# A four-layer macaron network in one launch: the routing choice moved into the second half's pass, decay sums as rows, and a re-ordered recurrence

### What is the reference?

```python
for attention, ffn in ((recurrent, quantum_ffn), (head_gla, experts_silu),
                       (window_attention, paired_experts), (channel_gla, experts_gated)):
    x = x + 0.5 * ffn(layernorm(x))
    x = x + attention(layernorm(x))
    x = x + 0.5 * ffn(layernorm(x))
# recurrent: a GRU (r, z, n gates) and a state-space cell, 256 serial steps, mixed by two gates
# head_gla: 4 heads, exp(cumsum(log_sigmoid(gate)) differences) as decay on masked q.k, then values
# window_attention: softmax in windows of 64, 8 heads
# experts_*: each token goes to the best 2 of 8 experts
```

### What was edited?

The choice block between the halves is dropped: the second half's pass (feed-forward, head attention, experts, channel attention) begins with the mean and centring of its own first tile, then runs the choice, with the tile's root, spread and normalisation put into the choice's waits. GpSimd's scatter waits for the slots and the scaled rows.

The head attention sums the logarithmic gates as rows of two parts (high and remainder), and one matmul per head with a selection matrix spreads them. The values' projection is cut in two, both mean squares are taken at once, and their logarithms follow the gate's logarithm.

In the recurrent pass the outputs of the last chunk and the norm of the next change places among the 16 steps, each output has a bank of its own, the variance is taken one block per step, and the two additions into x go from GpSimd to VectorE. The window attention gets ten `keep_clock` matmuls after each pair of windows. x is loaded in two pieces.

```diff
-    def turn(self, pe):
+    def turn(self, pe, norm=None):
...
+        if norm:
+            norm.var(pe, 0)
         tri, one = self.rows.tri16[:, 0:P], self.rows.tri16[:, P:2 * P]
         pe.wait_ge(sg["mask_ready"], 1)
         pe.matmul(self.pfx_ps, tri, m[:, :, :], start=True, stop=False, skip_group_check=True)
         for k in range(1, GC):
             pe.matmul(self.pfx_ps[:, k:GC, :], one, m[:, 0:GC - k, :], start=False, stop=(k == GC - 1),
                       skip_group_check=True)
+        if norm:
+            norm.spread(pe, 0)
         for c in range(GC):
             mm = pe.matmul(self.cnt_ps, one, m[:, c, :], start=(c == 0), stop=(c == GC - 1), skip_group_check=True)
         mm.then_inc(sg["prefix_ready"], 1)
...
         dv.tensor_tensor(self.mask[:, :, :], f1[:, :, :], f2[:, :, :], ALU.add).then_inc(sg["mask_ready"], 1)
+        if norm:
+            norm.root_at_once(dv, 0)
         dv.wait_ge(sg["tanh_ready"], 1)
         dv.tensor_scalar(wts[:, g, 0, :], th[:, :, 0], -0.25, 0.25, ALU.mult, ALU.add)
         dv.tensor_scalar(wts[:, g, 1, :], th[:, :, 0], 0.25, 0.25, ALU.mult, ALU.add)
 
+        if norm:
+            normalise()
         dv.wait_ge(sg["prefix_ready"], 1)
         pos = self.raw
         chain(dv.tensor_tensor(pos[:, :, :], self.pfx_ps,
...
-        dv.tensor_copy(self.rows.slots[:, g, :], slotf[:, :, :].rearrange("p j c -> p (j c)"))
+        dv.tensor_copy(self.rows.slots[:, g, :], slotf[:, :, :].rearrange("p j c -> p (j c)"))\
+            .then_inc(sg["slots_ready"], 1)
...
+def first_choice(sb, spare, sg, banks, psum, moe, rows, x):
+
+
+    def own(name, shape, dt=F32):
+        return sb("r_" + name, shape, dt)
+
+    whole_tiles = spare or [own(f"spare{i}", [P, TILE]) for i in range(6)]
+    sq = [t[:, :].rearrange("p (c d) -> p c d", c=4) for t in whole_tiles[0:2]]
+    rooms = iter([t[:, k * GC * moe.E:(k + 1) * GC * moe.E] for t in whole_tiles[2:6] for k in range(2)])
+    return Choice(own, sg, banks, psum, moe, rows, x, 0, sq, lambda n: next(rooms), 1, 7)
 
...
-                        for t in range(2):
-                            norm.centre(dv, t, tile(t))
-                            norm.root_at_once(dv, t)
-                            norm.normalise(dv, t, [(xn[t][:, :], whole)])
+                        norm.centre(dv, 0, tile(0))
+                        if routing:
+                            routing.choose(dv, norm, lambda: norm.normalise(dv, 0, [(xn[0][:, :], whole)]))
+                        else:
+                            norm.root_at_once(dv, 0)
+                            norm.normalise(dv, 0, [(xn[0][:, :], whole)])
+                        norm.centre(dv, 1, tile(1))
+                        norm.root_at_once(dv, 1)
...
+            def sum_rows(T):
+
+                pe.wait_ge(sg["gk_ready"], T + 1)
+                pe.wait_ge(sg["q_kept"], T + 1)
+                for b in range(BLK // 2):
+                    out = banks[1][0:LOW + H, b * SEQ:(b + 1) * SEQ]
+                    pe.matmul(out, gk[:, 2 * b, :], w["tri"][:, :], start=True, stop=False)
+                    mm = pe.matmul(out[:, P:SEQ], gk[:, 2 * b + 1, :], w["tri"][:, 0:P], start=False, stop=True)
+                mm.then_inc(sg["rows_ready"], 1)
 
...
                 mm.then_inc(sg["cum_ready"], 1)
 
             def spread(T, j):
 
-                if j < 2:
-                    pe.wait_ge(sg["q_kept"], T + 1)
+                if j == 0:
+                    pe.wait_ge(sg["rows_kept"], T + 1)
+                elif j == 1:
                     pe.wait_ge(sg["k_kept"], T + 1)
                 else:
                     pe.wait_ge(sg["decay_ready"], T * PAIRS + j - 1)
-                for c in range(2):
-                    b, h = j // 2, 2 * (j % 2) + c
-                    out = banks[1 + j % 2][:, c * SEQ:(c + 1) * SEQ]
-                    pe.matmul(out, gk[:, 2 * b, h:h + 1].broadcast_to((P, P)), w["tri"][:, :],
-                              start=True, stop=False)
-                    mm = pe.matmul(out[:, P:SEQ], gk[:, 2 * b + 1, h:h + 1].broadcast_to((P, P)),
-                                   w["tri"][:, 0:P], start=False, stop=True)
-                mm.then_inc(sg["exponent_spread"], 1)
+                pe.matmul(banks[1 + j % 2][:, :], pick[:, j, :], rows[:, :], start=True, stop=True)\
+                    .then_inc(sg["exponent_spread"], 1)
 
             def scores(T, j, c):
...
+            def log_mean(T, c):
+                ac.wait_ge(sg["ms_ready"], 2 * T + c + 1)
+                ac.activation(lms[c][:, :], banks[7 - c][:, :], ACT.Ln, bias=ones.eps[:, :]).then_inc(sg["log_ms"], 1)
 
             def root_mean(T, c):
-                ac.wait_ge(sg["ms_ready"], 2 * T + c + 1)
-                ac.activation(lms[:, :], banks[7][:, :], ACT.Ln, bias=ones.eps[:, :]).then_inc(sg["log_ms"], 1)
                 ac.wait_ge(sg["log_ms"], 2 * T + c + 1)
-                ac.activation(rms[c][:, :], lms[:, :], ACT.Exp, scale=-0.5).then_inc(sg["rms_ready"], 1)
+                ac.activation(rms[c][:, :], lms[c][:, :], ACT.Exp, scale=-0.5).then_inc(sg["rms_ready"], 1)
 
             def decay(T, j):
                 ac.wait_ge(sg["decay_ready"], T * PAIRS + j + 1)
...
                     log_gate(T)
-                    keep_g_v(T, p)
+                    if not fresh:
+                        log_mean(T - 1, 0)
+                        log_mean(T - 1, 1)
+                    keep_g(T, p)
+                    keep_v(T, 0)
                     if not fresh:
                         root_mean(T - 1, 0)
...
+            def select_rows():
+
+                dv.memset(gk[:, :, :], 0.0).then_inc(sg["gk_cleared"], 1)
+                for h in range(H):
+                    dv.tensor_tensor(pick[:, h, :], ident[0:LOW + H, h:h + 1].broadcast_to((LOW + H, P)),
+                                     ident[0:LOW + H, LOW + h:LOW + h + 1].broadcast_to((LOW + H, P)), ALU.add)
+                dv.wait_ge(sg["gk_cleared"], 1)
+
...
                 chain(dv.tensor_tensor(lo[:, :, :], lmin[:, :, :], l1[:, :, :], ALU.subtract), T, 2)
-                dv.tensor_scalar(gk[:, :, :], lo[:, :, :], 1.0 / 16.0, None, ALU.mult).then_inc(sg["gk_ready"], 1)
+                dv.tensor_scalar(gk[:, :, LOW:LOW + H], lo[:, :, :], 1.0 / 16.0, None, ALU.mult)
+                dv.tensor_scalar(gk[:, :, 0:H], lo[:, :, :], 1.0 / 16.0, None, ALU.mult).then_inc(sg["gk_ready"], 1)
+
+            def keep_rows(T):
+
+                dv.wait_ge(sg["rows_ready"], T + 1)
+                dv.tensor_copy(rows[:, :], banks[1][0:LOW + H, :]).then_inc(sg["rows_high"], 1)
+                dv.wait_ge(sg["rows_high"], T + 1)
+                cut = slice(LOW, LOW + H)
+                dv.tensor_tensor(rows[cut, :], banks[1][cut, :], rows[cut, :], ALU.subtract)\
+                    .then_inc(sg["rows_kept"], 1)
...
                         values(T, j)
+                        keep_clock(pe, banks[1][:, 0:2 * P], tri16, 10)
...
+            def var_block(c, b):
+                pe.wait_ge(sg["squared"], c + 1)
+                mm = pe.matmul(norm.ps[0:P, b:b + 1], norm.sq[:, b * P:(b + 1) * P], norm.ones[:, 0:1],
+                               start=True, stop=True)
+                if b == norm.blocks - 1:
+                    mm.then_inc(sg["var_ready"], 1)
 
...
                         project_s(0)
                     for t in range(STEPS):
                         step(c, t, p)
-                        if not fresh and t == 0:
+                        if more and t == 0:
                             pe.wait_ge(sg["in_kept"], c + 1)
-                            gate(c - 1, 1 - p, 0)
-                        if not fresh and t == 2:
-                            gate(c - 1, 1 - p, 1)
-                        if not fresh and t == 4:
+                            norm.mean(pe, chunk(c + 1))
+                        if not fresh and t in (1, 2):
+                            gate(c - 1, 1 - p, t - 1)
+                        if more and t in (3, 4, 5, 6):
+                            var_block(c + 1, t - 3)
+                            keep_clock(pe, banks[5 - p][:, 0:2 * P], tri16, 7)
+                        if not fresh and t == 7:
                             state_out(c - 1, 1 - p)
-                        if not fresh and t == 5:
+                        if not fresh and t == 8:
                             input_out(1 - p)
-                        if not fresh and t == 6:
+                        if more and t == 9:
+                            norm.spread(pe, c + 1)
+                        if not fresh and t == 10:
                             hidden_out(c - 1, 1 - p)
-                        if more and t == 7:
-                            if fresh:
-                                pe.wait_ge(sg["in_kept"], 1)
-                            else:
+                        if more and t == 11:
+                            project_in(c + 1, 1 - p)
```

(140 more changed lines are left out.)

231 lines of the change are left out of this document (105 added, 126 removed).

### What does the profiler show before the change?

How to read it: one execution, slowest core, us unless ns; L and a number is a source line. 1 busy time by engine, 2 the same in 40 slices (tenths; PEclk the granted TensorE clock), 3 DMA queues, 4 the chain that set the end, 5 groups by cost and what they waited for, 6 DMA issues and landing times. The chain is left out here.

```text
span 5724.5 us, 77326 instructions
## 1 busy us (share of the span) xinstructions
PE 4735.9 (83%) x22426; PEld 3387.9 (59%) x22426; DVE 3576.2 (62%) x8801; ACT 2492.9 (44%) x4920; POOL 1910.4 (33%) x2122
## 2 busy tenths in 40 slices
PE   6699999877898868699797977877969898868793
PEld 3267777633776646487565644445656676656672
DVE  6744343377675555577676756665768785656683
ACT  4633333255785546588343423322434451121352
POOL 0011111104432414334372422222437444536444
PEclk9877575588999979899898968777979898978896
DMA  9190000001671000177100000000000680000483
GB/s 385 42 309 17 0 0 0 1 0 58 221 258 68 18 8 17 55 259 255 34 20 1 1 1 0 0 0 1 1 9 21 201 269 27 16 10 21 145 282 115
DMA packets 133009, 449.78 MB, mean 79 GB/s; under 512 B 27377, under 2 KB 33521, under 8 KB 114721
## 3 DMA queue, kind: packets, MB, share of 16 engines
q1 hardware_dynamic: 73440, 330.78, 16.9%
q0 software_dynamic: 32768, 67.17, 3.9%
q10 hardware_dynamic: 26496, 48.25, 2.2%
HBM read 307.66 MB, written 176.18 MB: 85 GB/s over the span
## 5 line engine op out<-in xcount | busy, mean ns | idle before, releaser
L289 POOL DMA_INDIRECT dispatched<-rows,slots x512 | 503.9, 984 | 543.4 <-DVE block_table L465 235.8
L2697 POOL TENSOR_TENSOR p_keep<-p_z,p_hist 128x32 f32<-128x32 f32 x256 | 64.4, 252 | 1002.5 <-ACT p_z L2656 1002.5
L2405 POOL TENSOR_TENSOR p_keys<-p_k,k_others 128x512 f32<-128x512 f32 x128 | 142.0, 1146 | 453.3 <-ACT p_k L2347 453.3
L296 POOL DMA_INDIRECT rows<-expert_out,slots x256 | 246.6, 963 | 104.9 <-issue 54.4
L60 PE MATMUL bank<-tri 128*128 128x256 bf16 x1438 | 260.6, 337 | 0.0
L2653 ACT ACTIVATE p_r<-bank,b_r 128x32 f32<-128x32 f32 x256 | 73.5, 287 | 401.0 <-PE bank L2555 401.0
L102 PE MATMUL bank<-x_sb,k_first 128*128 (+1 forms) x224 | 148.0, 748 | 120.1 <-PEq L2796 66.6
L2734 DVE SCALAR_TENSOR_TENSOR p_rh<-bank,k_others,p_r 128x32 f32<-128x32 f32 x256 | 63.6, 249 | 289.9 <-PE bank L2557 226.8
L2555 PEld LDWEIGHTS bank<-p_hist,k_others 128*128 128x128 f32 x512 | 124.9, 280 | 163.8 <-DVE p_hist L2747 115.9
L2306 PEld LDWEIGHTS bank<-p_turned,p_vals 128*128 128x128 f32 x1024 | 171.2, 257 | 65.8 <-ACT p_turned L2358 36.6
L60 PEld LDWEIGHTS bank<-tri 128*128 128x128 bf16 x1438 | 179.3, 133 | 35.6
(11 more groups left out here) (1284 smaller groups left out, 15115.3 us busy)
## 6 DMA issues: line engine op xcount, KB each, us to landing
p2e_wbuf<-weights SPq DMA_DIRECT2D x46, 1026.5 KB, 5.7
p3e_wbuf<-weights SPq DMA_DIRECT2D x46, 1026.5 KB, 5.7
expert_out<-turned_out ACTq DMA_DIRECT2D x184, 256.0 KB
dispatched<-m_w_high SPq DMA_DIRECT2D x36, 1024.0 KB, 27.1
p6e_wbuf<-weights SPq DMA_DIRECT2D x46, 768.0 KB, 5.3
p7e_wbuf<-weights SPq DMA_DIRECT2D x46, 768.0 KB, 5.4
p2e_xin<-dispatched SPq DMA_DIRECT2D x46, 256.0 KB, 6.0
p3e_xin<-dispatched SPq DMA_DIRECT2D x46, 256.0 KB, 5.6
```

The source lines that it names most:

```text
L289: pool.indirect_dma_start(out=self.disp, out_offset=bass.IndirectOffsetOnAxis(ap=self.slots[:, g, at:at + 1], axis=0), in_=self.rows[:, g ...
L296: pool.indirect_dma_start(out=out, out_offset=None, in_=self.ybuf, in_offset=bass.IndirectOffsetOnAxis(ap=self.slots[:, g, at:at + 1], axi ...
L2405: pool.tensor_tensor(keys[n % 4][:, :, :], one, w["head_keys"][:, :, :], ALU.mult)\
```

### How long did it take before?

| What | Value |
|---|---|
| profiled execution | 5726.29 us, span 5724.5 us |
| busy PE / PEld / DVE / ACT / POOL | 83% / 59% / 62% / 44% / 33% of the span |
| p1, about 310 to 1122 us | granted clock 0.50 to 0.76 in stretches of 40 us |
| p3a, 1775 to 2015 us | PE busy 208.36 of 240.00 us, granted clock 0.95 |
| p5, 3245 to 3900 us | PE busy 517.88 of 655.00 us, DVE 412.59, granted clock 0.76 |
| nine `keep_clock` matmuls at 610 us | 2.11 us |
| seams, 1245 to 1298 and 5030 to 5078 us | granted clock 0.68 and 0.64 |

### What was expected?

Three places were taken to decide the time: the recurrent pass (paced by TensorE's clock), seam latency, and head attention's spreads and table loads. Terms -120, -37, -60, -8, -15 gave 5708.8 - 240, about 5465 us, range 5330 to 5590.

### Faster or slower?

Run time went down by 4.9%.

The changed kernel takes 5435.31 us (median of 4 runs, 5417.25 to 5457.69); beside it the kernel before takes 5717.72 us (4 runs, 5694.19 to 5730.66). The ratio is 0.9512, with a 95% interval of 0.9459 to 0.9566. The profiled execution took 5446.61 us, its span 5444.5 us, 280.0 us shorter than the span before.

A forecast was written before the change was run, and what follows sets the result against it.

The forecast's parts named there:

- Recurrent term: Recurrent pass of 256 serial steps: removing the mid-chunk stall behind which the clock fell gives -120 us.
- I count on about half: Recurrent pass: a clock held full throughout would give 585 us, 225 less; about half was counted, -120 us.
- Two reasons given beside it: Recurrent pass: mean and variance move to the chunk's start; variance is cut into four single-block steps with fill beside each.
- Head attention: Head attention tiles: rows and selections replace spreads, batched logarithms remove table loads; 4 us for each of 16 tiles, -60 us.
- Seams: Seam between halves: 11.3 us of pure latency, some 2.5 us stay, so 9 us go, four times: -37 us.
- Load of x: Start of the kernel: the split load of x gives -8 us.
- Window attention: Window attention: fill costs little where TensorE waits, and a clock above 0.76 may return 20 us: -15 us.
- The price of the fill that was feared: Window attention: with the clock at half, the fill costs 64 x 2.1 = 134 us on its path.
- The way to end slower that the forecast named as the strongest: Clock at half in both passes, fill costs 134 us, row latency eats head attention's gain: about 5800 us; slower 0.04.

### Why was the prediction right overall, and wrong in two of its terms?

The forecast was 5465 us, 240 less than before; it became 5435.3. The sum came out well because two terms that were far off stood against each other; that they cancelled so far was luck.

**The main cause of the gain is the recurrent pass, and in it one part of the change: the two 512-wide additions into x left GpSimd for steps in which VectorE has room.** With that edit alone, the kernel before went from 5732.45 to 5487.46 us (ratio 0.9551, 0.9514 to 0.9588), and the recurrent pass from 1102.1 to 871.9 us; the whole change has 873.9 there, and profiles of one and the same recurrence differ by up to 40 us. Undoing that part alone in the changed kernel gave 5732.54 us, no faster than before.

**How it costs so much.** An addition on GpSimd took 1.26 or 1.50 us. Beside it VectorE's 32-wide product in the serial ring took 1.16 or 1.40 us instead of 0.19, TensorE sat idle for 1.03 and 1.23 us, and right behind the granted clock fell to half; all eight falls of the pass before stand within 4 us of such a wait. The two waits themselves come to some 2.3 us in a chunk of 16 steps. The clock costs more: at half, a step took 3.41 us instead of 2.08, since TensorE's own 512-wide matmuls and its filling then fill it. The Trainium skill says, in "SBUF — State Buffer", section "Who interferes with whom", that a VectorE instruction with two inputs in SBUF contends with a GpSimd instruction that reads SBUF, and it calls the shared port pair behind this an exclusive lock; the trace agrees, with 1.16 and 1.40 us for a product of two such tiles that ends with GpSimd's addition, and 191 to 194 ns for all 256 of them once the additions were gone.

**Recurrent term: -120 us forecast, -228.2 measured.** The mechanism was right, the stall in mid-chunk and the clock behind it. The step that failed is "I count on about half": the full clock's worth had been worked out as 225 us, and only half of it was counted. After the change the clock was at 1.00 from 510 to 780 us, with 19 steps in 40 us, and fell three times elsewhere between 310 and 870 us; even so the pass gave 228.2 us, and in a run where the clock stayed at 1.00 from 310 to 830 us it took 841.4 us, 260.7 less than before. Two reasons given beside it carried nothing that shows: with the variance in one step again the changed kernel took 5433.7 us, the same; and the additions alone reached as much in the pass with the norm where it had always stood. "Off GpSimd" was also too short a reason: on VectorE at the old steps 7 and 8, the first of which has the 512-wide centring, the additions left TensorE idle for 0.47 or 0.48 us, the clock went on falling, and the kernel took 5658.4 us.

**Head attention: -60 us forecast, 35 us slower measured.** The step that failed prices the tile by the TensorE and ScalarE time taken out of it (the spreads by broadcast columns, table loads), 4 us for each of 16 tiles. The old spreads did go, but a tile is a chain: from the gate's logits to the first head's values it took 16.28 us before (1878.52 to 1894.80) and 16.22 after (1639.75 to 1655.97). What the spreads gave up, the new links took: sums as rows, a copy and a subtraction of 0.68 us each on VectorE, then the selection, with TensorE idle for 2.65 us at the end. So at full clock a tile kept its length, 32.2 us with the new form (seen in a run that fills this wait) and 31.7 to 32.5 with the old. The loss on top is the clock, which the sum did not have at all: every tile after the change has a fall of the clock, and takes 34.0 to 34.2 us at 0.89 or 0.90, the first of each half 38.2 and 42.5 at 0.72 and 0.68 (31.7 and 29.4 before, at 0.83 and 0.90). Over the first half's tiles the mean fell from 0.97 to 0.87. Putting the old tiles back into the changed kernel gave 5399.08 us against 5435.31, with the first half's tiles at 223.4 us instead of 242.2 and a clock of 0.98. What makes the clock fall in the new tiles stays open: with the wait of 2.65 us filled, the falls came elsewhere, the mean was 0.87 still and the time 5429.3 us.

**Seams: -37 us forecast, about -44 measured.** The choice between a pass's halves now stands at the head of the second half. The four seams gave 14.1, 10.7 and 11.8 us, and 7.0 in the head attention (the stretch over its seam and second half, 333.7 us before, is 326.7 with the old tiles and the choice at the head). The price of 9 us each, read from the 11.3 us of latency at the seam, was near. No run undid this part alone, but the first seam's stretch takes 163.8 to 164.4 us in the three profiles without it and 148.5 to 152.2 in the five with it.

**Load of x: -8 us forecast, -8.1 measured.**

**Window attention: -15 us forecast, -33.5 in the two profiles.** With ten matmuls that nobody reads after each pair of windows, the clock was 0.92 instead of 0.76, as was thought. The size of the gain is uncertain: the stretch takes 857.9 to 877.3 us in three profiles without the fill and 841.4 to 846.2 in five with it, so 12 to 36 us. The price of the fill that was feared, 134 us, did not appear.

Against the terms, the recurrence gave 108 us more, the windows up to 21 more and the seams 7 more, while the head attention gave about 95 less. The way to end slower that the forecast named as the strongest, the clock staying at half in both passes, did not come about, though the recurrence showed its part of it with the additions back on GpSimd (0.52). Named with it was that the rows' latency would eat the head attention's gain, and that did happen.

### What carries over to other kernels?

In a serial ring, look for the one small operation whose longest duration is far above its median (0.19 us against 1.40 here), and at what a neighbouring engine does at that moment; moving wide side work to another engine helps only in a step where that engine has room. When such a stall is followed by a fall of the granted clock, price the stall by the step time at both clocks, in full, and not by its own length. Work taken off TensorE was worth nothing here where a tile's chain, from its first input to the operation that all wait for, kept its length; measure that chain before and after. And compare tiles of equal clock with each other: that shows whether a loss lies in the order of work or in the clock.

### What did the hardware show that was not expected?

Idle times of about a microsecond stood ahead of long stretches at half clock. With the additions back on GpSimd in the changed kernel, the clock was at half, 1.2 GHz, behind 1.04 and 1.22 us, and from 430 to 1110 us, with such waits coming again, it averaged 0.52, although TensorE was busy for 40.00 of 40.00 us in a stretch at 0.50. With waits of 0.47 and 0.48 us, the additions on VectorE at the old steps, it fell as well behind most of them, but the pass averaged 0.70.

A fall needs no such wait: in the changed kernel the clock fell three times between 310 and 870 us, in the recurrent pass, with no wait of more than 0.18 us in the 20 us ahead, each time at or right behind steps with the variance's one-column matmuls. Why it falls there in some chunks and not in others no run shows.

Filling for the clock's sake is not free once the clock has fallen: nine such matmuls took 1.15 us at full clock and 2.11 us at half, where TensorE, these matmuls included, was busy without a gap and was what the step waited for. In the head attention 22 of them, put into a wait of 2.65 us, moved the fall of the clock to behind the variance's one-column matmuls and left its mean at 0.87; TensorE was busy for 248.32 of 251.00 us there.
